# Key transform moved ahead of the dots, taps dealt over three slots, and a lighter last routing chain

## The edit

In the loop, the keys of pairs 2 and 3 are computed and read out at the head of slot 3 (before, behind that slot's dots, with the read-out of pair 3 behind the exponential); pairs 0 and 1 are both read out ahead of slot 2's exponential. The taps go three to each of slots 1, 2 and 3. ScalarE's copy of the padded input comes ahead of that of the transposed softmax, and its copy to `xw` moves from slot 0 to slot 1. In the late chain the normalised tokens of batches 5 to 7 are written by ScalarE alone and copied into the rows, where VectorE made a second version (`plain_halves`); `full_blocks(0)` moves from between the two parts of batch 7's `token_norm` to just ahead of its logits, with its counts taken earlier; `read_table(0)` moves behind batch 7's top two; the first four blocks' `take_weights` all come in batch 7; ScalarE's first Gelu moves from after the loop into the last group with dots; and the dummy products are dealt out anew. The core of the diff:

```diff
@@ -683,17 +685,11 @@
                     g = t // TG
                     if t % TG == 0:
                         wait(act, norm2_ready, g - 1)
-                    if b < LATE:
-                        ins = nc.scalar.activation(xn2[:, g % 2, t % TG], x1[:, t], ACT.Identity, scale=rstd[:, t:t + 1],
-                                                   bias=nm[:, t:t + 1])
-                    else:
-                        ins = nc.scalar.activation(row16[:, t, 0:C], x1[:, t], ACT.Identity, scale=rstd[:, t:t + 1], bias=nm[:, t:t + 1])
+                    ins = nc.scalar.activation(xn2[:, g % 2, t % TG], x1[:, t], ACT.Identity, scale=rstd[:, t:t + 1], bias=nm[:, t:t + 1])
                     if t % TG == TG - 1:
-                        if b < LATE:
-                            ins.then_inc(half2_ready, 1)
-                            act.wait_ge(half2_ready, g + 1)
-                            ins = nc.scalar.copy(row16[:, t - TG + 1:t + 1, 0:C], xn2[:, g % 2])
-                        ins.then_inc(high2_ready, 1)
+                        ins.then_inc(half2_ready, 1)
+                        act.wait_ge(half2_ready, g + 1)
+                        nc.scalar.copy(row16[:, t - TG + 1:t + 1, 0:C], xn2[:, g % 2]).then_inc(high2_ready, 1)
...
@@ -752,39 +748,47 @@
                 dst = aa[:, nxt % 2, pr, :].rearrange("p (n ty c) -> p ty n c", n=2, c=WSZ)
                 nc.scalar.mul(dst, turn[a_turn[pr]][:].rearrange("p (ty n c) -> p ty n c", n=2, c=WSZ), 1.0 / WS).then_inc(a_ready, 1)
 
+            def values_out(g, u):
+
+                t, v = tile(g, u - 4)
+                if real(t):
+                    wait(act, z_done, at(t, TG, v + 1))
+                    wait(act, att_done, at(t, 1, -1))
+                    nc.scalar.copy(zs[:, t % 2, v], zb[:].rearrange("p (a b) -> p a b", a=PAIRS)).then_inc(z_ready, 1)
+
             def body(g):
                 nxt = sh(g, 1)
                 for u in range(TG):
-                    t, v = tile(g, u - 4)
-                    if real(t):
-                        wait(act, z_done, at(t, TG, v + 1))
-                        wait(act, att_done, at(t, 1, -1))
-                        nc.scalar.copy(zs[:, t % 2, v], zb[:].rearrange("p (a b) -> p a b", a=PAIRS)).then_inc(z_ready, 1)
-                    t, v = tile(g, u - 3)
-                    if real(t):
-                        wait(act, pt_done, at(t, TG, v + 1))
-                        wait(act, z_done, at(t, TG, v - 1))
-                        nc.scalar.copy(pt[:, v % 2], ptb[:].rearrange("p (a b) -> p a b", a=PAIRS)).then_inc(pt_ready, 1)
+                    if u == 3 and real(nxt):
+                        keys_out(nxt, 2)
+                        keys_out(nxt, 3)
+                    values_out(g, u)
                     for b, k in due("xs", g, u):
                         if b <= 4:
                             second_xs(b)
                     for b, k in due("gate_out", g, u):
                         if b <= 4:
                             gate_out(b)
-                    if real(nxt):
-                        if u == 1:
-
-                            wait(act, x16_done, at(nxt, 1, 1))
-                            wait(act, conv_done, at(nxt, 1, -2))
-                            if is_step(nxt, 0):
-                                act.wait_ge(zeroed, 1)
-                            src = half(turn[X16])
-                            nc.scalar.copy(xsp[:, nxt % 3, :, 1:1 + HI, 2:2 + WI],
-                                           src.rearrange("p (m y c) -> p m y c", m=IG, y=HI)).then_inc(xsp_ready, 1)
-                            for b_, k in due("ranks_out", g, u):
-                                ranks_out(b_)
-                    if u in (2, 3) and real(nxt):
-                        keys_out(nxt, 2 * (u - 2))
+                    if u == 1 and real(nxt):
+
+                        wait(act, x16_done, at(nxt, 1, 1))
+                        wait(act, conv_done, at(nxt, 1, -2))
+                        if is_step(nxt, 0):
+                            act.wait_ge(zeroed, 1)
+                        src = half(turn[X16])
+                        nc.scalar.copy(xsp[:, nxt % 3, :, 1:1 + HI, 2:2 + WI],
+                                       src.rearrange("p (m y c) -> p m y c", m=IG, y=HI)).then_inc(xsp_ready, 1)
+                    t, v = tile(g, u - 3)
+                    if real(t):
+                        wait(act, pt_done, at(t, TG, v + 1))
+                        wait(act, z_done, at(t, TG, v - 1))
+                        nc.scalar.copy(pt[:, v % 2], ptb[:].rearrange("p (a b) -> p a b", a=PAIRS)).then_inc(pt_ready, 1)
+                    if u == 1 and real(nxt):
+                        for b, k in due("ranks_out", g, u):
+                            ranks_out(b)
+                    if u == 2 and real(nxt):
+                        keys_out(nxt, 0)
+                        keys_out(nxt, 1)
                     t, v = tile(g, u)
                     if real(t):
                         wait(act, sub_ready, at(t, TG, v + 1))
@@ -792,8 +796,9 @@
                         wait(act, sum_ready, at(t, TG, v - 1))
                         nc.scalar.activation(pe_[:, v % 2], sc[:, v % 2], ACT.Exp,
                                              scale=SCALE / XS / XS).then_inc(exp_ready, 1)
-                    if u in (2, 3) and real(nxt):
-                        keys_out(nxt, 2 * (u - 2) + 1)
+                    if is_step(g, NG - 1) and u == TG - 1:
+                        act.wait_ge(zeroed, 2)
+                        nc.scalar.activation(spare[:], spare[:], ACT.Gelu)
...
@@ -816,7 +821,7 @@
                         wait(act, att_done, at(prv, 1, 1))
                         wait(act, yt_done, at(prv, 1, -1))
                         nc.scalar.activation(ys[:, prv % 2, :], attb[:], ACT.Identity, scale=1.0 / (XS * WS), bias=ybias[:, 0:1]).then_inc(y_ready, 1)
-                    if u == 0 and real(g):
+                    if u == 1 and real(g):
 
                         wait(act, z_done, at(g, TG, -TG))
...
-            nc.scalar.activation(ybias[:], ybias[:], ACT.Gelu)
...
 
-            def plain_halves(b, k):
-
-                wait(dve, ln2_ready, b + 1)
-                for t in tiles_of(b)[2 * k:2 * k + 2]:
-                    g = t // TG
-                    if t % TG == 0:
-                        wait(dve, norm2_ready, g - 1)
-                    rstep(nc.vector.tensor_scalar(xn2[:, g % 2, t % TG], x1[:, t], rstd[:, t:t + 1], nm[:, t:t + 1], ALU.mult, ALU.add))
-
...
+            def counted():
+
+                rstep(nc.vector.tensor_tensor(tbl[:, 3], cnt[:], base, ALU.subtract))
+
             def count_full(part):
 
                 rstep(nc.vector.tensor_copy(tbl[:, 0:2], cst_sb[:, 2:4]))
-                rlink(nc.vector.tensor_tensor(tbl[:, 3], cnt[:], base, ALU.subtract))
+                if part == 1:
+                    counted()
+                dve.wait_ge(route_step, rn[0])
                 rlink(nc.vector.tensor_scalar(tblu[:, 0], tbl[:, 3], float(P - 1), float(P), ALU.add, ALU.max))
...
@@ -1231,14 +1232,18 @@
                             for k in parts(b, "norm", g, u):
                                 token_norm(b, k)
                         if b >= LATE:
-                            for k in parts(b, "halves", g, u):
-                                plain_halves(b, k)
                             for k in parts(b, "low", g, u):
                                 low_half(groups(b)[k])
+                        if b == NB - 1 and parts(b, "norm", g, u) == [0]:
+                            counted()
+                        if b == NB - 1 and parts(b, "logits", g, u):
+                            full_blocks(0)
                         for k in parts(b, "logits", g, u):
                             gate_logits(b)
                         for k in parts(b, "top", g, u):
                             top_two(b, k)
+                        if b == NB - 1 and len(parts(b, "top", g, u)) > 0:
+                            read_table(0)
                         for k in parts(b, "index", g, u):
                             top_index(b, k)
                         for k in parts(b, "classes", g, u):
@@ -1248,16 +1253,12 @@
                             if b == SHARED:
                                 dve.wait_ge(att_done, NG)
                                 dve.wait_ge(w1_ready, TG + 1)
-                            if b >= SHARED:
-                                for d in range(2 * (b - SHARED), 2 * (b - SHARED) + 2):
+                            if b == NB - 1:
+                                for d in range(4):
                                     take_weights(d, 0)
                                     take_weights(d, 1)
                         for k in parts(b, "place", g, u):
                             positions(b)
-                        if b == SHARED + 1 and parts(b, "norm", g, u) == [0]:
-                            full_blocks(0)
```

(30 more changed lines are left out.)

## What the kernel has to compute

```python
x = x + _L0_conv_ref(_ln_c(x), ...)       # x: 32 x 16 x 16 x 64
t = _to_tokens(x)                         # 8192 tokens
t = t + _L0_ffn_ref(_ln_t(t), ...)

# _L0_conv_ref: 8 heads of 32, windows of 8 x 8
local_out = _conv(v, w_local) + b_local   # 3 x 3
dots = jnp.einsum('bhid,bhjd->bhij', qw, kw) * SCALE
attn = jax.nn.softmax(dots, axis=-1)
out = _conv(jnp.einsum('bhij,bhjd->bhid', attn, vw) + local_out, w_out) + b_out   # windows folded back

# _L0_ffn_ref: 8 experts, 2 for each token
gate_logits = xf @ Wg + bg
top_w, top_i = jax.lax.top_k(gate_logits, 2)
top_w = softmax(top_w)
out = sum over e of w_dense[:, e] * (gelu(xf @ W1[e] + b1[e]) @ W2[e] + b2[e])
```

## Where the time went without the edit

| | before |
|---|---|
| median of three runs | 467.13 us (467.08 to 471.24) |
| the profiled execution's own time | 466.88 us |
| its span | 465.1 us |
| mean granted TensorE clock | 0.976 of full speed |
| PE busy | 411.9 us (89%) |
| DVE busy | 358.3 us (77%) |
| ACT busy | 333.6 us (72%) |
| POOL busy | 302.1 us (65%) |
| idle of PE before the dots (L1460), most of it for `aa` | 33.0 us |

### Its profile

One profiled execution on the slowest core, in us unless ns is written; L12 is line 12 of the kernel. 1 busy time (PEld: TensorE's weight loads), 2 busy tenths in 40 slices (PEclk: granted clock), 3 DMA queues, 4 the chain that ended last, 5 costly groups with the idle time before them and its releaser, 6 DMA issues.

```text
span 465.1 us, 12477 instructions
## 1 busy us (share of the span) xinstructions
PE 411.9 (89%) x3921; PEld 279.7 (60%) x3921; DVE 358.3 (77%) x1256; ACT 333.6 (72%) x889; POOL 302.1 (65%) x386
## 2 busy tenths in 40 slices
PE   8899879789877978978978969878899999999995
PEld 8354335344444535535535435434899999999995
DVE  4579878876697797797797779889885788788632
ACT  2566667777687786766777756441998899998894
POOL 4243342755744787787787765755777777777775
PEclk9999899999999999989999979989999999999999
DMA  9917500000000000000000000102432222222220
GB/s 225 213 47 176 122 1 1 1 1 1 2 1 1 7 20 19 12 25 13 13 25 20 7 29 26 36 24 70 103 90 74 71 58 57 59 74 72 74 55 0
DMA packets 36169, 22.42 MB, mean 48 GB/s; under 512 B 13649, under 2 KB 33856, under 8 KB 36105
## 3 DMA queue, kind: packets, MB, share of 16 engines
q1 hardware_dynamic: 30264, 14.70, 14.1%
q0 software_dynamic: 4960, 6.45, 4.2%
q10 hardware_dynamic: 880, 0.48, 0.6%
HBM read 13.07 MB, written 9.27 MB: 48 GB/s over the span
## 4 chain that ended last, share of the span: by engine, by line
PE 62%; DVE 18%; issue 9%; ACT 5%; POOL 5%; DMA 0%; POOLq 0%; ACTq 0%; DVEq 0%
PE bank L1644 16%; PE bank L1460 9%; PE bank L1630 8%; PE bank L1489 6%; PE bank L1478 5%; DVE mx L1153 4%; PE bank L1502 4%; DVE sm L1161 2%; DVE sc L1156 2%; ACT aa L753 2%; PE bank L1516 2%; PE bank L1398 1%; DVE st L1185 1%; POOL out L656 1%; PE bank L1463 1%
## 5 line engine op out<-in xcount | busy, mean ns | idle before, releaser
L641 POOL TENSOR_TENSOR pn<-pe_,rs 128x512 f32<-128x512 f32 x64 | 67.6, 1057 | 87.1 <-DVE rs L1164 86.9
L1460 PE MATMUL bank<-aa,bd 64*64 64x256 f32 x512 | 72.2, 400 | 33.0 <-ACT aa L753 31.6
L617 POOL DMA_INDIRECT rows_hbm<-rowb,posu x64 | 65.2, 1019 | 22.6 <-issue 18.5
L656 POOL DMA_INDIRECT out<-bt,zs x63 | 63.0, 1001 | 20.1 <-issue 14.6
L1153 DVE TENSOR_REDUCE mx<-bank 128x8 f32<-128x512 f32 x64 | 43.8, 685 | 41.2 <-PE bank L1460 41.0
L1460 PEld LDWEIGHTS bank<-aa,bd 64*64 64x64 f32 x512 | 32.9, 135 | 66.7 <-ACT aa L753 37.0
L1463 PE MATMUL bank<-pt,bt 64*64 64x256 f32 x512 | 72.2, 401 | 0.7 <-ACT pt L767 0.7
L762 ACT COPY zs<-bank 128x512 f32<-128x512 f32 x64 | 37.4, 584 | 35.0 <-PE bank L1463 34.3
L793 ACT ACTIVATE pe_<-sc 128x512 f32<-128x512 f32 x64 | 40.6, 635 | 22.9 <-DVE sc L1156 22.6
L1156 DVE TENSOR_TENSOR sc<-bank,mx 128x512 f32<-128x512 f32 x64 | 44.3, 691 | 2.2
L1276 DVE SCALAR_TENSOR_TENSOR bt<-bank,zs 128x64 f32<-128x64 f32 x91 | 25.5, 280 | 24.8 <-PE bank L1644 23.2
(11 more groups left out here) (293 smaller groups left out, 1051.7 us busy)
## 6 DMA issues: line engine op xcount, KB each, us to landing
zs<-rows_hbm SPq DMA_DIRECT2D x91, 66.0 KB, 1.9
wloc<-in_L_conv_w_local SPq DMA_DIRECT2D x2, 1152.0 KB, 9.1
rows_hbm<-zrow SPq DMA_DIRECT2D x1, 1914.0 KB, 13.2
x_sb<-in_x SPq DMA_DIRECT2D x3, 512.0 KB, 10.8
wloc<-in_L_ffn_W SPq DMA_DIRECT2D x2, 512.0 KB, 6.5
rows_hbm<-rowb,posu POOLq DMA_INDIRECT x64
out<-bt,zs POOLq DMA_INDIRECT x63, 2.3
wrec<-in_w2b SPq DMA_DIRECT2D x1, 520.0 KB, 5.4
```

The source lines that it names most:

```text
L617: nc.gpsimd.indirect_dma_start(out=rows_hbm, out_offset=bass.IndirectOffsetOnAxis(ap=posu[:, t:t + 1], axis=0), in_=rowb[:, t], in_offset= ...
L641: nc.gpsimd.tensor_tensor(pn[:, v % 2, :].rearrange("p (h j) -> p h j", h=HEADS), pe_[:, v % 2], rs[:, v % 2].unsqueeze(2).broadcast_to([P ...
L656: nc.gpsimd.indirect_dma_start(out=out, out_offset=bass.IndirectOffsetOnAxis(ap=idx_j, axis=0), in_=ob[:, j % LANES], in_offset=None, boun ...
L1460: scored = nc.tensor.matmul(dots[v % 2][same, w * 2 * P:(w + 1) * 2 * P], xq[same, t % 2, 2 * v + w], aa[same, t % 2, :, j0:j0 + WT], star ...
```

## Forecast, written ahead of the run

The prediction took late keys to stop a nearly full TensorE, with TensorE, VectorE and GpSimd limits near, a serial last routing chain and TensorE-bound blocks. 467.1 - 13 - 3 = 451 us, 8 times in 10 between 442 and 460 us.

## On the chip

The kernel now needs 3.0% less time.

The changed kernel takes 455.66 us (median of four runs, 452.83 to 456.78) against 467.11 us for the kernel before in the same comparison: ratio 0.970, 95% interval 0.9649 to 0.9752. That is faster by 11.5 us, less than the 16 us that were forecast, and inside the range. Ratios are taken without disturbed executions, medians with them. The profiled execution took 454.82 us; its span is 453.0 us where the span before was 465.1 us.

The account below looks back on a forecast made before the run.

Parts of the forecast that it names:

- The attention stage gives 13 us: Attention loop: TensorE's first dots wait 29.0 us for late keys; somewhat under half, 13 us, comes back.
- only as cover for their copy: Attention loop, slot 3: its dots and three taps cover the keys' copy, so the 29.0 us wait all but vanishes.
- The feared wait for the copy to `xw`: Attention stage: the later copy to xw can stop the first keys of slot 2; no separate size given.
- The late chain gives 3 us: Last routing chain, serial up to the first block: savings less what full_blocks gives back, net about 3 us.
- the forecast 2.2: Last norm: without full_blocks between its parts, the second can start at 307.25 instead of 309.50, saving 2.2 us.
- 2.0 us as forecast: Last routing chain: the VectorE halves, two runs of about 1.18 us, leave the chain, saving 2 us more.
- The table load of 1.28 us: Last routing chain: the 1.28 us table load behind the last ranks goes into the loop.
- the forecast 2.5 us: Ahead of the last logits: full_blocks, about 4 us, partly in VectorE's wait for the gate, gives back some 2.5 us.
- The blocks shift as they are: Blocks behind the routing chain: bound by TensorE, they shift as they are, with no loss put in the sum.

## Looking back

### Why the prediction was right in sum and wrong in two steps

The prediction said 451 us; 455.66 us was measured, within its range of 442 to 460. It was the sum of three statements, and their errors in part cancelled: that the total came so near is in part luck.

**The attention stage gives 13 us: right in kind, under-sized, and credited to the wrong part.** The statement was that TensorE stops once in each group of four tiles because the last transformed keys are copied out behind the exponential, and that somewhat under half of this wait would come back. The wait of the dots for the keys went from 31.6 us (start to 330 us) to 0.6 us, and the attention's last output product came 16.6 us earlier, at 283.2 instead of 299.8 us. Between the first and the last output product TensorE's idle time fell by 13.1 us, from 34.9 to 21.8 us; by an estimate at most 4.9 of the 16.6 us are a granted clock that stood at half for about 3.4 us of TensorE's work where it did for 13.2 us before. The new order of the attention stage is the main cause of the measured gain: the attention order alone, with the late chain as before, gave a ratio of 0.9652 (interval 0.9577 to 0.9726), as much as the whole change with 0.970.

The step that failed is to credit that gain to the moved keys, with the taps (the nine products of the convolution) only as cover for their copy. With only the keys moved the ratio was 0.9807 (0.9711 to 0.9904), about half of the gain, and its profiled execution had only a small part of it: 245.4 us from the first to the last output product where the kernel before has 248.3. The keys' wait vanished there too (0.5 us), and other waits grew: to 10.6 us for the padded copy, 8.7 us for VectorE to free the dots' bank and 7.1 us for the transposed softmax. A reading of this, from single groups and not shown by itself: the step of a group has four slots, one tile's dots in each, and nine taps in slot 1 make the way to the dots of slot 2 long (4.9 us in one group with the taps put back in one slot, 3.8 us in one with three in each), while the dots of slot 3 and of the next slot 0 stand 2.7 and 2.8 us apart in both. VectorE, which needs 0.69 + 0.69 + 0.68 us for each tile's maximum, subtraction and sum, then waits after the long slot and holds TensorE up after the short one. VectorE's waits for dots from 60 us on fit: 35.4 us before, 28.6 with the keys alone, 13.1 with keys, dealt-out taps and new order of copies. With the taps back in one slot the first-to-last time rose from 232.0 to 238.6 us and VectorE's wait to 23.5 us; with ScalarE's old order of copies it rose to 235.0 us and the padded product waited 11.3 us. So the whole gain needs the taps and the copies besides the keys; how much these two would bring with the keys left in place was not run. A part of the stage is now bounded by TensorE, busy 38.73 of 40 us from 100 to 140 us where it had 34.33. From 180 to 220 us, where rows are sent, it is not: TensorE has 35.46, VectorE 36.60 and GpSimd 33.00 of 40 us, and what bounds that part is not shown. The feared wait for the copy to `xw` came (the trace gives its tile as `bt`), but small, 3.4 us in four waits.

**The late chain gives 3 us: about right as far as the first block, 2.0 us.** The terms of this sum held within 0.6 us each. The last norm's second part followed the power at once: from the end of its first part to its last value it takes 2.84 us where it took 5.17, 2.3 us for the forecast 2.2. With VectorE's second version of the halves gone, it is 4.60 us from there to the transposes for the gate where it was 6.59, 2.0 us as forecast (of the two runs that were read as about 1.18 us, the second took 1.02). The table load of 1.28 us left the path: from the ranks' first product to the first block it is 1.76 us where it was 2.84, 1.1 us. The Trainium skill, in "ScalarE: Activation LUTs", section "What ACT_TABLE_LOAD costs", gives about 1283 ns for this load; the trace agrees, with 1283 ns for each. The table work ahead of the last logits gave back more than the forecast 2.5 us: the gate's output was ready at 299.13 us and taken up at 302.58, 3.45 us later where it was 0.35 us before, a loss of 3.1 us. The four make a gain of 2.3 us, and 0.3 us went elsewhere in the chain. One thing was not foreseen, but costs little: TensorE now waits 3.24 us for that table, then the granted clock falls from 1.00 to half, and the 16 dummy products behind take 5.31 us. The ranks' first product comes at 307.33 us, 0.87 us after the classes that it needs (306.46 us); before, it came 0.64 us after them.

**The blocks shift as they are: wrong, they take 6.5 us more.** This is the step that failed most: a cost was put at nothing. The blocks took 143.91 us instead of 137.44. With the late chain alone, the attention as before, they took 143.89 us and the whole kernel's ratio was 1.0012 (0.9957 to 1.0067): the chain's gain of 2.0 us is lost again, with nothing left over. The diff showed the cause and it was left out of the sum: the weights of the first four blocks all come in the last batch, behind the table. When the first block's product starts, VectorE still has these eight copies (2.67 us), the positions and six further copies (2.04 us) ahead of its first combination, in the kernel after:

```profile
307.64 2.67 DVE L1132 COPY x_sb<-wrec 128x418 f32 x8 [0.96 <-issue]
310.22 0.38 DVE L999 TENSOR_TENSOR pr_<-rk,cnt 128x224 f32<-128x224 f32 x1
...
312.04 2.04 DVE L1132 COPY wloc<-wrec 128x418 f32 x6 [0.41 <-issue]
314.01 0.27 DVE L1277 SCALAR_TENSOR_TENSOR bt<-bank,zs 128x64 f32<-128x64 f32 x1
```

The first block's product and the first combination were, in the kernel before:

```profile
327.66 0.62 PE L1630 MATMUL bank<-zs,x_sb 128*128 128x128 f16 x8 [1.38 <-ACT zs L844]
...
329.93 0.28 DVE L1276 SCALAR_TENSOR_TENSOR bt<-bank,zs 128x64 f32<-128x64 f32 x1
```

In the kernel after, with the wait that follows:

```profile
309.09 0.62 PE L1629 MATMUL bank<-zs,x_sb 128*128 128x128 f16 x8 [0.30 <-ACT zs L849]
...
314.66 0.23 PE L1639 MATMUL bank<-x_sb,seq 128*128 128x128 f16 x1 [1.39 <-DVE bt L1280]
```

The combination comes 4.92 us after the first product (309.09 to 314.01) where it came 2.27 us after it before (327.66 to 329.93), and the third block's second product waits 1.39 us for its bank. The clock behind it, in windows (busy PE first, the clock third from last):

```profile
313.00:314.00 1.00, 0.27 (x5) 0.10 (x2) 1.00 (x4) 1.00 (x5) 0.70 (x2) 1.00 0.46 117
314.00:315.00 1.00, 0.34 (x4) 0.35 (x4) 0.96 (x5) 0.43 (x2) 0.69 (x2) 1.00 0.38 74
...
317.00:318.00 1.00, 1.00 (x8) 1.00 (x9) 0.93 (x4) 0.41 (x2) 0.70 (x2) 0.50 0.42 57
```

TensorE is busy 0.27 and 0.34 us in the two microseconds from 313 to 315, and from about 316.7 to 326.7 us the granted clock is 0.50, 1.2 GHz of 2.4, with TensorE busy throughout. Its mean of 0.53 from 316 to 327 us is worth about (1 - 0.53) x 11 = 5.2 us of full speed, and with the wait of 1.39 us this makes 6.6, the 6.5 us as closely as it can be read. The run that shows it is the changed kernel with VectorE's copies of weights four blocks ahead instead of seven, so that the six copies come behind the first combination: the wait is gone, the clock stays at 1.00 from 316 to 327 us, the blocks take 138.5 us, and the kernel's ratio is 0.9573 (0.9472 to 0.9673). Of the 1.1 us by which these blocks are longer than before, 0.85 us are one stop of TensorE at 332.50 us, whose cause the trace does not show. The Trainium skill, in "TensorE: Matmul & The Clock Gate", section "What's actually happening" of Part 1, says that activity releases a throttle which is the default, and that the two states are 1.2 and 2.4 GHz; the trace agrees in the levels, 0.50 and 1.00.

So the errors went opposite ways: the attention gave 3.6 us more than forecast, the chain gave 1.0 us less, and the blocks, put at no loss, lost 6.5 us. The sum, -16.6 - 2.0 + 6.5 = -12.1 us, is the difference of the two spans, 465.1 and 453.0 us.

### What to carry to other kernels

A wait that is taken away from the fullest engine can come back as others: here the early keys alone gave about half of the gain in the ratio, and the rest came with the taps spread over three slots and the copies in another order. When work moves out of a serial chain, follow it to where it lands: copies put behind the chain's end delayed the first combination, and a wait of 1.39 us there, with the half clock behind it, goes with a loss of 6.5 us in the blocks. When two changes are made at once, measure each alone; here one brought as much as both together (ratio 0.9652 against 0.970) and the other no gain that can be seen (1.0012).

### What was not expected of the hardware

A wait of only 1.39 us, with two thinly used microseconds around it, was followed by about 10 us at half the granted clock although TensorE was busy all that time (11.00 of 11.00 us from 316 to 327 us). The same came in the kernel with the late chain alone: a wait of 1.38 us, then a mean clock of 0.52 from 336 to 346 us with TensorE busy 10.00 of 10.00 us. The idle stretch of 3.24 us earlier in the chain was followed by a mean clock of 0.63 over 4.6 us, about 3.4 us at half by this mean. In the kernel with VectorE's copies four blocks ahead, an idle stretch of 3.6 us gave the same short drop (0.63) and no later one.
